# Chunked ridge attention with a feed-forward block: the steps of a turn in another order

## The diff under test

In a round, `AU` of turn r + 2 now comes right behind `OUT`, `NB` one turn further ahead (r + 3) behind it, then `HID` and `Y3`; on VectorE `X3` follows the state update; on ScalarE the copy for `Y3` precedes both gelus. On POOL the power of turn r + 1 (with `AT`) comes ahead of `LO1` of turn r - 1. The planner's weights of `GE0`, `GE1`, `X3` and `OUT` are raised, it now books POOL's time for the power, and the step `MB` of batches 2 and 3 is placed only after an `NB` of an earlier batch. No instruction is added or removed; every step keeps its code.

```diff
-                  W=1.2, ..., Y3=.45, GE0=2.2, GE1=2.2)
-DVE_WEIGHT = dict(AU=.75, AT=1.4, X3=.45, Y3=.5, OUT=.95)
+                  W=1.2, ..., Y3=.45, GE0=2.5, GE1=2.5)
+DVE_WEIGHT = dict(AU=.75, AT=1.4, X3=.85, Y3=.5, OUT=1.55)
...
-                if t <= now["pe"]:
+                if t <= now["pe"] and (b < 2 or ("NB", CPB * (b - 1) - 1) in where):
                     del mask_at[b]
                     order.append(("MB", b))
...
+            if step == "AT":
+                now["pool"] = max(now["pool"], end) + .8
+                at["factor", c] = now["pool"] + .1
+                now["pool"] += .75
...
         elif step == "X3":
-            now["dve"] = max(now["dve"], at["AT", c] + 1.5) + DVE_WEIGHT[step]
+            now["dve"] = max(now["dve"], at["factor", c]) + DVE_WEIGHT[step]
...
     for r in range(-4, turns + 3):
-        for step, n in (("LF", r + 4), ("LO1", r - 1), ("AT", r + 1), ("LR", r + 3), ("OUT", r - 2), ("X3", r + 1), ("NB", r + 2),
-                        ("HID", r), ("GE0", r), ("AU", r + 2), ("LO0", r), ("Y3", r + 1), ("GE1", r)):
+        for step, n in (("LF", r + 4), ("AT", r + 1), ("LR", r + 3), ("LO1", r - 1), ("OUT", r - 2), ("AU", r + 2), ("NB", r + 3),
+                        ("X3", r + 1), ("HID", r), ("Y3", r + 1), ("GE0", r), ("LO0", r), ("GE1", r)):
             if 0 <= n < turns:
                 turn.append((step, n))
```

More of the change, by code:

```diff
@@ L44 @@
 ACT_WEIGHT = dict(T=.95, KL=.65, LG=.35, KC=.65, KT=.65, KA=.65, KB=.65, VA=.65, VB=.65, G=1.35, FT=1.1, FB=.4, QT=.65, SP=.65, SX=2.4, SV=.95, S=.45, U=2.1,
-                  W=1.2, Y=.9, YT=1.0, Z=.45, ZT=.55, BQ=.65, BO=.65, NB=.45, Y3=.45, GE0=2.2, GE1=2.2)
-DVE_WEIGHT = dict(AU=.75, AT=1.4, X3=.45, Y3=.5, OUT=.95)
+                  W=1.2, Y=.9, YT=1.0, Z=.45, ZT=.55, BQ=.65, BO=.65, NB=.45, Y3=.45, GE0=2.5, GE1=2.5)
+DVE_WEIGHT = dict(AU=.75, AT=1.4, X3=.85, Y3=.5, OUT=1.55)
 POOL_WEIGHT = dict(LO0=1.25, LO1=1.25)
```

## The computation

```python
def step(S, qkv):                       # one chunk of one head
    Qc, Kc, Vc = qkv
    G = Kc.T @ Kc + RIDGE_EPS * I
    W = jnp.linalg.solve(G, Kc.T @ Vc)
    U = U0
    for _ in range(POWER_K):            # 2
        U, _ = jnp.linalg.qr(W @ U)     # rank 8
    Wr = U @ (U.T @ W)
    S_new = DECAY_ALPHA * S + Wr
    out = SCALE * (Qc @ S_new)
    return (S_new, out)

x = x + ska_block(layernorm(x))         # ska_block has its own norm, gain, bias and residual
h = gelu(layernorm(x) @ binarize(w1).T + b1)
x = x + h @ binarize(w2).T + b2
```

## Baseline

| what | value |
|---|---|
| median of 3 runs | 894.43 us (890.83 to 905.5) |
| the profiled execution's own time | 900.93 us |
| span of the profile | 899.1 us |
| busy: TensorE, VectorE, ScalarE, GpSimd | 783.1, 631.7, 490.1, 227.4 us |
| TensorE and VectorE busy, 200 to 400 us | 186.97 and 185.92 us |
| TensorE and VectorE busy, 400 to 500 us | 75.83 and 65.57 us |
| TensorE and VectorE busy, 800 to 820 us | 18.05 and 12.71 us |

### Its profile

How to read it: one execution, slowest core, us unless ns; L and a number is a source line. 1 busy time by engine, 2 the same in 40 slices (tenths; PEclk the granted TensorE clock), 3 DMA queues, 4 the chain that set the end, 5 groups by cost and what they waited for, 6 DMA issues and landing times.

```text
span 899.1 us, 34359 instructions
## 1 busy us (share of the span) xinstructions
PE 783.1 (87%) x14730; PEld 530.6 (59%) x14730; DVE 631.7 (70%) x1336; ACT 490.1 (55%) x1068; POOL 227.4 (25%) x297
## 2 busy tenths in 40 slices
PE   4999999999999998988687687888798888899996
PEld 2555555565555555656455565666576666677775
DVE  3666399089998999980798988889953304666664
ACT  1864444555455454554444465556566665466665
POOL 4666100201001100000201012652012203555554
PEclk9999999999999999999879888999999999899999
DMA  8555211653455636655734645344456432222210
GB/s 313 155 159 167 77 62 42 205 177 122 139 162 160 185 72 168 185 162 168 162 79 119 188 116 159 103 135 116 107 154 138 104 93 69 62 82 74 77 43 30
DMA packets 174662, 114.43 MB, mean 127 GB/s; under 512 B 134128, under 2 KB 152944, under 8 KB 173488
## 3 DMA queue, kind: packets, MB, share of 16 engines
q1 hardware_dynamic: 168784, 91.00, 36.8%
q0 software_dynamic: 5728, 21.24, 7.5%
HBM read 61.22 MB, written 50.99 MB: 125 GB/s over the span
## 4 chain that ended last, share of the span: by engine, by line
PE 66%; DVE 13%; issue 9%; DMA 5%; ACT 4%; SPq 1%; POOL 1%; POOLq 0%; DVEq 0%; ACTq 0%
PE psum L1286 25%; PE psum L1332 6%; PE psum L1531 6%; PE psum L1541 5%; DVE outer L1142 4%; PE psum L1473 3%; PE psum L1511 3%; DVE work L1148 3%; PE psum L1504 2%; PE psum L1388 2%; PE psum L1375 2%; PE psum L1362 2%; PE psum L1423 2%; DVE state L1204 2%; PE psum L1497 1%
## 5 line engine op out<-in xcount | busy, mean ns | idle before, releaser
L1286 PE MATMUL psum<-wkv,xhat 128*128 128x512 f32 x512 | 240.3, 613 | 4.3 <-ACT xhat L834 4.3
L1142 DVE SCALAR_TENSOR_TENSOR outer<-work,rd 128x992 f32<-128x992 f32 (+30 forms) x248 | 189.6, 764 | 8.9 <-DVE rd L1136 0.3
L1148 DVE TENSOR_TENSOR work<-work,outer 128x992 f32<-128x992 f32 (+30 forms) x248 | 176.3, 711 | 8.6
L1286 PEld LDWEIGHTS psum<-wkv,xhat 128*128 128x128 f32 x512 | 93.2, 192 | 105.3 <-issue 99.5
L871 ACT COPY kv<-psum 128x512 f32<-128x512 f32 x128 | 75.1, 587 | 120.8 <-PE psum L1286 120.5
L1002 ACT ACTIVATE late<-psum,b1c,alpha 128x128 f32<-128x128 f32 x256 | 96.7, 461 | 49.6 <-PE psum L1531 49.6
L759 POOL TENSOR_TENSOR hsplit<-late,hsplit 128x512 f16<-128x512 f32 x64 | 77.4, 1211 | 142.4 <-ACT hsplit L1007 142.3
L1531 PEld LDWEIGHTS psum<-y3t,s1t 128*128 128x128 f16 x1024 | 61.3, 102 | 17.7 <-issue 16.7
L1531 PE MATMUL psum<-y3t,s1t 128*128 128x128 f16 x1024 | 66.9, 227 | 4.4 <-DVE y3t L1232 4.0
L1541 PE MATMUL psum<-s2t,hsplit 128*128 128x256 f16 x512 | 63.7, 279 | 4.0 <-POOL hsplit L759 2.7
L1332 PE MATMUL psum<-kv 128*64 128x128 f32 x1024 | 64.4, 280 | 0.0
(11 more groups left out here) (130 smaller groups left out, 1279.5 us busy)
## 6 DMA issues: line engine op xcount, KB each, us to landing
gc_d<-gc SPq DMA_DIRECT2D x32, 384.0 KB, 2.5
schur_mem<-gc_d SPq DMA_DIRECT2D x32, 384.0 KB, 4.2
f_d<-late SPq DMA_DIRECT2D x16, 512.0 KB, 3.6
late<-f_d SPq DMA_DIRECT2D x32, 256.0 KB, 2.7
sv_d<-sv SPq DMA_DIRECT2D x16, 384.0 KB, 3.1
lead_d<-work POOLq DMA_DIRECT2D x4, 1024.0 KB, 5.0
schur_mem<-lead_d SPq DMA_DIRECT2D x32, 128.0 KB, 4.3
r_d<-pt SPq DMA_DIRECT2D x16, 256.0 KB, 2.2
```

What stands on the lines that cost most here:

```text
L1142: V.scalar_tensor_tensor(out=tile, in0=a[:, t, t + 1:HALF].unsqueeze(2).broadcast_to([P, m, HALF]), scalar=rd[:, t:t + 1], in1=a[:, t, t + ...
L1148: V.tensor_tensor(rest, rest, tile, ALU.subtract).then_inc(swept, 1)
L1286: ins = mm(dst[:], xnt[:, c, t], wkv[:, n, t, BANK * half:BANK * (half + 1)], start=t == 0, stop=t == KT - 1)
```

## Forecast, written ahead of the run

The prediction took TensorE, together with one wait before AT, to bound the last sixth, where only turns run. It summed 894.4 - 9.6 (turns) - 1 (power at the end) = 884 us, range 873 to 896.

## Measured

The edit saved 1.0% of the run time.

| kernel | median | runs | profiled execution, span |
|---|---|---|---|
| before | 894.43 us | 890.83 to 905.5 | 900.93, 899.1 us |
| changed | 886.8 us | 883.0 to 892.66 | 883.96, 882.2 us |

The ratio is 0.9895 with a 95% interval of 0.9855 to 0.9936, so 9.4 us of 894.43 (6 to 13 us). Measured again on another chip, it was 0.9895 (0.9844 to 0.9946). Ratios leave disturbed executions out; so they are not the quotients of the medians.

What follows compares the result with a forecast made beforehand.

Steps and rivals of the forecast that it cites:

- a turn of 6.5 us: Last sixth, turns alone: covering the state update cuts a turn from 7.10 to about 6.5 us, 9.6 us over sixteen turns.
- The power's term: Kernel's very end: POOL's last power going ahead of a low half should give about 2 us, half counted.
- The mixed part: Before 766 us: new order worth little, but replanning with other weights can move stalls by some us either way.
- the strongest way to the other side: Mixed part: sweeps and small inverses placed worse on VectorE, two 8 us stalls, ending about 900 us; chance of slower 0.06.

## Looking back

### Why the prediction was right, and where its terms were off

The main cause of the measured 0.9895 is the one that was forecast: in the stage where turns run alone, TensorE no longer waits for the state update between the operator's product (`AU`) and its use (`AT`), and a turn falls from 7.10 to 6.16 us. With the new list in the last rounds alone, and everything before unchanged, the turn was 6.16 us and the whole 0.9882 of before. So the forecast of 884 us, about 10 under before, met 886.8 by the right mechanism. That the number came so close is partly luck: its parts were off in three places that nearly cancel.

**The turn was mis-sized.** The prediction took TensorE's busy time, 6.4 us per turn, as the floor and a turn of 6.5 us; measured is 6.16, a gain of 0.94 and not 0.6 us, or 15 us over sixteen turns and not 9.6. One turn of before on TensorE (`OUT`, `NB`, `AU`; the `AT`s stand at 800.99 and 808.09):

```profile
801.93 1.91 PE L1541 MATMUL psum<-s2t,hsplit 128*128 128x256 f16 x16
...
803.77 0.63 PE L1497 MATMUL psum<-late,mblock 32*32 32x256 f32 x8
...
806.13 1.08 PE L1504 MATMUL psum<-late 128*128 128x256 f32 x4
```

From the start of `AU` to that of `AT`, with `Y3` between them, it took 1.96 us, of which the steps themselves need 0.95 + 0.22 = 1.17 by the changed kernel: 0.79 us gone, where the record marks 0.65 us as idle. From `AT` to `OUT` it took 0.94 us with the wait and 0.87 without it, and from `OUT` to the next step 1.84 us with `NB` behind it and 1.75 with `AU`. So some 0.3 us of what went away stood as busy time in the record. The floor was to be summed from start to start of steps that follow each other without a wait. The Trainium skill says in "Perfetto Trace Analysis", section "Identifying the Most-Contended Engine", that matmul busy time is a poor measure of how near the engine is to its limit; the trace agrees, with 6.40 us busy per turn before and 6.16 us for the same work after, so that here it was too high as a floor.

**The power's term was in the wrong place.** It was priced only at the end of the kernel, at 1 us, for no longer waiting for a low half. There it brought nothing: from the last `AT` to the end it is 20.4 us after and 20.1 before, and the last power still follows a low half. Its worth lies in every turn. With the power put back behind the second low half of an earlier turn, all else as changed, the turn is 7.77 us and the one execution measured took 922.63 us: the update stays covered, but TensorE waits 1.43 us for the scaled rows. Both halves of the change are needed, and the prediction named the second only in passing.

**The mixed part gave time back.** The prediction let it move by some us either way; it cost. By the prediction's count sixteen turns at 0.94 us are 15 us, the measured gain is 9.4, so about 5.5 us went back. The sixteen did not stay sixteen either: the replanned order ends the solves sooner and leaves 21 turns to run alone. As the strongest way to the other side the prediction named two new stalls of 8 us; one of 7.52 came, in place of one of 4.01. Half of the 5.5 us is seen in the traces: where the last small inverse, a block of VectorE steps for batch 3, holds VectorE for 8 us, TensorE of the changed kernel waits 7.52 us and then runs three steps at the fallen clock for 1.9 us more, 9.4 us together, where the kernel before lost 4.01 + 2.7 = 6.7. With that inverse in eight pieces, which the turns' steps can go between, the changed kernel took 874.17 us beside 882.76. The other 3 us are not located. Executions of the same plan spread by more than that in that part: two profiles of the changed kernel place the opening copy of batch 2 at 767.71 and 774.44 us, and from there to the end both take 115 us.

**What stays open.** The list needs its weights: with the new list and the old weights the gain was gone (0.9999), although the turn alone was 6.16 us; with the old list, the new weights gave 0.9931. Used from round 17 on, with the new weights, the new list gave 0.9795 and 0.9817. So in the mixed part the old list is the better one, by 9.3 us on the chip where both ran (873.43 beside 882.76). In the plan with the new list 10 turns stand before the last solve, with the old list and the same weights 18. It is tempting to blame that number, but the changed kernel also ends its solves sooner (the last small inverse at 735 us instead of 765), and splitting all small inverses, which brought 14 turns there, gave 0.9852 and settled nothing. Which step of the list costs in the mixed part was not tried.

### What to carry to other kernels

Put a step's product and its use as many independent steps apart as the buffers allow, then look for the next engine in the loop: here covering VectorE's update alone would have been lost to a 0.7 us power that stood behind 1.2 us of other work on POOL. Take an engine's floor from start-to-start times of steps that run without a wait, and not from its busy share. An order made for steps that run alone need not be the one for steps that fill another stage's gaps: two orders, the second from the round where the other work ends, took 873.43 us where one order throughout took 882.76, on the same chip.

### What the runs showed of the hardware that was not expected

One long wait costs TensorE more than its length. After 7.52 us of idling the next `AT` took 1.91 us and not 1.03, with a granted clock of 0.84 from 720 to 740 us; matmuls at about half speed answer to the 1.2 GHz level of the clock. A second profile of the changed kernel shows the same after 7.51 us.

What shorter waits cost is not the same each time. With the new weights and the new list from round 17 on, two waits of 1.76 and 2.46 us stand in one turn at the last small inverse. In one profile of this kernel the granted clock stayed at 1.00 and the steps behind them at full speed. In another profile of it the same waits were followed by an `AT` of 1.91 us and an `OUT` of 2.52 us instead of 1.03 and 1.91, with a granted clock of 0.91 from 762 to 782 us. The kernel before with the new list from round 14 on has waits of 1.77 and 2.46 us, then 1.48 and 3.18 us, at 0.91. What decides between the two outcomes is not shown. Behind the waits of 0.84 to 0.89 us that eight pieces left in three turns the clock stayed at 1.00, and these pieces were worth 8.6 us against one block.
